# Casting the weights in the DMA, and storing their bf16 copies in the first pass

## The diff under test

The staging tiles and the casts by ScalarE and POOL are gone. POOL issues transfers that cast on the way from the fp32 or int32 tensor into the bf16 slot, for the first x tile too, which VectorE cast before. SyncE still issues the bf16 stores and loads. `g_last`, `u_last` and `d_last`, the last pass in which a chunk is cast, and in which it is stored, return 0 for all. The last down product takes 8 of its tiles from a new tile `fbuf`, of the size of `pst`.

```diff
-ACT_PRO = ("cq0 cq1 ek0 cq2 cq3 eq0 cq4 rc0.0 ...
+ACT_PRO = ("ek0 eq0 rc0.0 rc0.1 ek1 eq1 ...
 def g_last(m):
-    return 1 if m % 3 == 2 else 0
+    return 0
 def u_last(m):
-    return 2 + m % 3
+    return 0
 def d_last(i):
-    return 2 + i // 2 % 3
+    return 0
...
-    pst = sb("pst", 4 * 1024, I32)
+    fbuf = sb("fbuf", 8 * 1024, BF16)
...
+        def store_wq(i):
+            wq_landed(s, i // 3, i % 3)
+            s.dma_start(out=wq_s[i],
+                        in_=wq_buf[:, i % 3 * 2048:(i % 3 + 1) * 2048]).then_inc(
+                            st_wq[i % 3], 16)
...
                 if gu_cast(kind, M):
-                    for a in range(2):
-                        fill_p(TILE_NO[kind, M, a])
                     if gu_stored(kind, M):
-                        s.dma_start(out=src[m], in_=here).then_inc(st[m], 16)
+                        gu_landed(s, kind, M)
+                        s.dma_start(out=src[m], in_=here).then_inc(st[slot], 16)
...
+        def cast_x0():
+            for c in range(NCH):
+                g.dma_start(out=xy[0][:, c * DM:(c + 1) * DM],
+                            in_=x_in[0, c * 128:c * 128 + 128, :]).then_inc(
+                                s_x0[c], 16)
+        def cast_wq(i):
+            pr, t = divmod(i, 3)
+            if pr:
+                g.wait_ge((p_k, p_q, p_v)[t], pr)
+                wq_stored(g, i - 3)
+            g.dma_start(out=wq_buf[:, t * 2048:(t + 1) * 2048],
+                        in_=wq_in[i]).then_inc(c_wq[t], 16)
         def cast_gu(M):
...
                 if M >= 3:
                     g.wait_ge(used, 2 * (M - 2))
                     if gu_stored(kind, M - 3):
-                        g.wait_ge(st[(M - 3) % NCK], 16)
-                o = M % 3 * 2048 + a * 1024
-                cast(TILE_NO[kind, M, a], buf[:, o:o + 1024])
+                        gu_kept(g, kind, (M - 3) % NCK)
+                g.dma_start(out=buf[:, slot * 2048:(slot + 1) * 2048],
+                            in_=src[M % NCK]).then_inc(done[slot], 16)
+        def cast_ring(n):
+            if not is_cast(n):
+                return
+            kind, sg, h2, i = ring_source(n)
+            if n >= NR:
+                g.wait_ge(p_ring, n - NR + 1)
+                ring_stored(g, n - NR)
+            src = wo_in[h2 * NJ + i] if kind == "w" else wd_in[h2 * NCK + i]
+            g.dma_start(out=ring[:, n % NR * 1024:(n % NR + 1) * 1024],
+                        in_=src).then_inc(c_ring[n % NR], 16)
...
-        g.wait_ge(v_q, 2)
+        cast_x0()
+        for i in range(6):
+            cast_wq(i)
         cast_x(1)
+        for i in range(6, 9):
+            cast_wq(i)
+        for n in range(NR):
+            cast_ring(n)
+        for i in range(9, 12):
+            cast_wq(i)
         for M in range(3):
             cast_gu(M)
+        for n in range(NR, 2 * NR):
+            cast_ring(n)
```

More of the change, by code:

```diff
@@ L54 @@
          "g19 g20 g21 g22 g23")
[L55 to L59, removed]
+ACT_PRO = ("ek0 eq0 rc0.0 rc0.1 ek1 eq1 rc1.0 rc1.1 ek2 eq2 ex0 ex1 "
+           "rc2.0 rc2.1 ek3 eq3 ex2 ex3 rc3.0 rc3.1")
+ACT_CY = ("ek0 sqa0 eq0 sqa1 ey0 ey1 rc0.0 rc0.1 ey2 ey3 ek1 sqb0 eq1 sqb1 "
           "s0 s1 rc1.0 s2 rc1.1 s3 ek2 s4 s5 s6 s7 eq2 s8 s9 s10 rc2.0 ek3 "
@@ L87 @@
 FROM_NEXT = ("k", "v", "q", "den", "ek", "eq", "rc", "kphi", "sk", "kv", "sv",
-             "qphi", "dr", "stc", "nu", "of", "cq", "cwp", "wp", "tx",
+             "qphi", "dr", "stc", "nu", "of", "wp", "tx",
              "ex")
@@ L168, in ring_loads, with gu_stores, store_head, ring_stores @@
 def ring_loads(n):
-    return sum(not is_cast(k) for k in range(n % NR, n + 1, NR))
+    return 16 * sum(is_cast(k) == is_cast(n) for k in range(n % NR, n + 1, NR))
 def gu_loads(kind, M):
[L175 to L198, removed]
+    return 16 * sum(gu_cast(kind, k) == gu_cast(kind, M)
+                    for k in range(M % 3, M + 1, 3))
+def gu_stores(kind, M):
+    return 16 * sum(gu_stored(kind, k) for k in range(M % 3, M + 1, 3))
+def store_head(n):
+    return n - n % 2 if ring_source(n)[0] == "w" else n
+def ring_stores(n):
+    n = store_head(n)
+    return 16 * sum(is_stored(k) and store_head(k) == k
+                    for k in range(n % NR, n + 1, NR))
 def build_nc():
@@ L297, in f_tile @@
         if i < 8:
-            return pst[:, i * 512:i * 512 + 512].bitcast(BF16)
+            return fbuf[:, i * 1024:i * 1024 + 1024]
         if i < 16:
@@ L319, in build_nc @@
     s_x0 = [sem(f"s_x0{i}") for i in range(NCH)]
-    s_ast = [sem(f"s_ast{i}") for i in range(3)]
-    s_pst = [sem(f"s_pst{i}") for i in range(4)]
     s_xbf = [sem(f"s_xbf{i}") for i in range(NSG)]
@@ L328, in build_nc @@
     s_ring = [sem(f"s_ring{i}") for i in range(NR)]
+    c_wq = [sem(f"c_wq{i}") for i in range(3)]
+    c_wg = [sem(f"c_wg{i}") for i in range(3)]
+    c_wu = [sem(f"c_wu{i}") for i in range(3)]
+    c_ring = [sem(f"c_ring{i}") for i in range(NR)]
     s_out = sem("s_out")
@@ L331, in build_nc @@
     s_fin = sem("s_fin")
[L333 to L337, removed]
+    st_wq = [sem(f"st_wq{i}") for i in range(3)]
+    st_wg = [sem(f"st_wg{i}") for i in range(3)]
+    st_wu = [sem(f"st_wu{i}") for i in range(3)]
+    st_ring = [sem(f"st_ring{i}") for i in range(NR)]
     p_bc = sem("p_bc")
@@ L349, in build_nc @@
     p_f = sem("p_f")
-    g_cast = sem("g_cast")
-    a_cast = sem("a_cast")
     a_ex = sem("a_ex")
@@ L365, in build_nc @@
     a_rstb = sem("a_rstb")
-    v_x0 = sem("v_x0")
     v_ex = sem("v_ex")
@@ L389, in cvap, with ring_landed, gu_landed, wq_landed @@
         return cv_sb[0:parts, CV[name][0]:CV[name][0] + 1]
-    def ast(i):
-        return hbuf[:, i % 3 * 4096:i % 3 * 4096 + 4096].bitcast(F32)
-    def ring_stored(eng, n):
[L397 to L401, removed]
+    def ring_landed(eng, n):
+        eng.wait_ge((c_ring if is_cast(n) else s_ring)[n % NR], ring_loads(n))
+    def gu_landed(eng, kind, M):
+        if kind == "g":
+            done = c_wg if gu_cast(kind, M) else s_wg
+        else:
+            done = c_wu if gu_cast(kind, M) else s_wu
+        eng.wait_ge(done[M % 3], gu_loads(kind, M))
+    def wq_landed(eng, idx, t):
+        if idx < NPR:
+            eng.wait_ge(c_wq[t], 16 * (idx + 1))
+        else:
+            eng.wait_ge(s_wq[t], 16 * (idx - 3))
+    def wq_stored(eng, i):
+        eng.wait_ge(st_wq[i % 3], 16 * (i // 3 + 1))
+    def gu_kept(eng, kind, m):
+        M = (g_last(m) if kind == "g" else u_last(m)) * NCK + m
+        eng.wait_ge((st_wg if kind == "g" else st_wu)[m % 3],
+                    gu_stores(kind, M))
+    def ring_stored(eng, n):
+        if is_stored(n):
+            eng.wait_ge(st_ring[store_head(n) % NR], ring_stores(n))
+    def wo_kept(eng, i):
+        ring_stored(eng, w_step(0, i // NJ, i % NJ))
+    def wd_kept(eng, i):
+        ring_stored(eng, n_step(d_last(i), i // NCK, i % NCK))
     def x_t(sg):
@@ L427, in _, with store_wo @@
             s.dma_start(out=dst[:], in_=src).then_inc(s_const, 16)
[L429 to L474, removed]
+        def store_wq(i):
[3 more added lines that the diff above has]
+                            st_wq[i % 3], 16)
+        def store_wo(n):
+            for k in (n, n + 1):
+                ring_landed(s, k)
+            s.dma_start(
+                out=wo_s[n:n + 2].rearrange("s p f -> p s f"),
+                in_=ring[:, n % NR * 1024:(n % NR + 2) * 1024].rearrange(
+                    "p (s f) -> p s f", s=2)).then_inc(st_ring[n % NR], 16)
         def x_transpose(sg):
@@ L497, in load_wq @@
             i = 3 * (idx % NPR) + t
-            s.wait_ge(st_wq[i], 16)
+            wq_stored(s, i)
+            if idx == NPR:
+                wq_stored(s, 9 + t)
             s.wait_ge((p_k, p_q, p_v)[t], idx)
@@ L510, in load_gu @@
                 if gu_cast(kind, M):
-                    for a in range(2):
-                        fill_p(TILE_NO[kind, M, a])
                     if gu_stored(kind, M):
-                        s.dma_start(out=src[m], in_=here).then_inc(st[m], 16)
+                        gu_landed(s, kind, M)
+                        s.dma_start(out=src[m], in_=here).then_inc(st[slot], 16)
                 else:
-                    s.wait_ge(st[m], 16)
+                    gu_kept(s, kind, m)
                     if gu_stored(kind, M - 3):
-                        s.wait_ge(st[(M - 3) % NCK], 16)
+                        gu_kept(s, kind, (M - 3) % NCK)
                     s.wait_ge(used, 2 * (M - 2))
@@ L528, in load_ring @@
                     if i % 2 == 1:
-                        fill_a(12 + n // 2)
+                        store_wo(n - 1)
                     return
-                s.wait_ge(st_wo[i // 2], 16)
+                wo_kept(s, i)
             else:
@@ L534, in load_ring @@
                 if sg <= d_last(i):
-                    fill_p(TILE_NO["d", sg, i])
                     if sg == d_last(i):
+                        ring_landed(s, n)
```

(113 more changed lines are left out.)

## The program it belongs to

```python
q, k, v = split(x @ w_qkv); q = phi(q); k = phi(k)   # phi = elu + 1
kv = k * v
for d in (sigmoid(alpha), sigmoid(beta)):            # one decay per head
    run_kv, run_ks = decay_scan(kv, d), decay_scan(k, d)
    out_d = q * run_kv / clip(sum(q * run_ks), 1e-6)
x = layernorm(x + concat(out_f, out_s) @ w_out)
h = silu(x @ (w_gate / 127).T) * (x @ (w_up / 127).T)
x = layernorm(x + h @ (w_down / 127).T)
```

## Where the time went without the edit

| what | before |
|---|---|
| time, median of 3 (1717.52 to 1831.84) | 1718.9 us |
| span of the profiled execution (slowest core) | 1722.8 us |
| spans of the 8 cores | 1708.9 to 1722.8 us |
| busy: PE, DVE, ACT, POOL | 1607.4 (93%), 987.2, 725.7, 330.8 us |
| moved by DMA | 374.95 MB, mean 218 GB/s |
| share of the 16 DMA engines: hardware queue, software queue | 67.7%, 4.9% |
| HBM read, written | 320.93, 46.14 MB |

### One profiled run, no edit

One profiled execution on the slowest core, in us unless ns is written; L12 is line 12 of the kernel. 1 busy time (PEld: TensorE's weight loads), 2 busy tenths in 40 slices (PEclk: granted clock), 3 DMA queues, 4 the chain that ended last, 5 costly groups with the idle time before them and its releaser, 6 DMA issues.

```text
span 1722.8 us, 24013 instructions; the slowest of 8 cores (1708.9 to 1722.8 us)
## 1 busy us (share of the span) xinstructions
PE 1607.4 (93%) x7247; PEld 725.9 (42%) x7394; DVE 987.2 (57%) x1170; ACT 725.7 (42%) x823; POOL 330.8 (19%) x284
## 2 busy tenths in 40 slices
PE   5675699899999999999999999999999999999998
PEld 2232344344444444444444444444444444444443
DVE  3964777366774687466764657545864556612212
ACT  3662556134551265423561355421664245611412
POOL 0003164253442522242310411001100000000000
PEclk9888899899999999999999999999999999999999
DMA  8979699787997979878886968756655645354931
GB/s 246 258 223 300 208 241 285 253 239 234 282 280 241 268 241 261 249 239 279 238 238 198 267 193 248 207 183 198 208 153 179 168 149 183 123 159 124 288 126 49
DMA packets 173999, 374.95 MB, mean 218 GB/s; under 512 B 68403, under 2 KB 68404, under 8 KB 173876
## 3 DMA queue, kind: packets, MB, share of 16 engines
q1 hardware_dynamic: 165812, 351.40, 67.7%
q0 software_dynamic: 8064, 22.02, 4.9%
HBM read 320.93 MB, written 46.14 MB: 213 GB/s over the span
## 4 chain that ended last, share of the span: by engine, by line
PE 78%; DMA 8%; ACT 5%; issue 3%; SPq 3%; DVE 2%; POOL 1%; another core or an unknown queue 0%; ACTq 0%; DVEq 0%; POOLq 0%
PE C_ps L723 16%; PE D_ps L723 15%; PE A_ps L691 10%; PE D_ps L832 7%; PE C_ps L832 7%; PE C_ps L808 6%; PE D_ps L808 6%; PE B_ps L691 5%; DMA pst<-wu 3%; ACT junk L958 1%; SPq L490 1%; DMA wo_s<-ring 1%; DMA xy<-x 1%; PE B_ps L768 1%; ACT L995 1%
## 5 line engine op out<-in xcount | busy, mean ns | idle before, releaser
L723 PE MATMUL C_ps<-y1T,wg_buf 128*128 128x512 bf16 x1510 | 362.6, 381 | 11.1 <-ACT sgb L995 9.8
L723 PE MATMUL D_ps<-y1T,wu_buf 128*128 128x512 bf16 x1501 | 361.8, 381 | 3.8 <-POOL wu_buf L631 2.0
L1132 DVE TENSOR_TENSOR hbuf<-D_ps,sgb 128x512 bf16<-128x512 f32 x192 | 130.4, 682 | 202.0 <-PE D_ps L723 113.4
L995 ACT ACTIVATE sgb<-C_ps,cv_sb 128x512 bf16<-128x512 f32 x192 | 129.1, 687 | 250.6 <-PE C_ps L723 229.7
L723 PEld LDWEIGHTS C_ps<-y1T,wg_buf 128*128 128x128 bf16 x1536 | 149.9, 98 | 196.0 <-issue 19.6
L723 PEld LDWEIGHTS D_ps<-y1T,wu_buf 128*128 128x128 bf16 x1536 | 150.9, 98 | 185.5 <-issue 6.2
L958 ACT ACTIVATE junk<-work,stat 128x1024 bf16<-128x1024 f32 x60 | 68.8, 1147 | 362.2 <-DVE stat L1117 229.1
L691 PE MATMUL A_ps<-xT,wq_buf 128*128 128x512 bf16 x880 | 201.7, 379 | 0.8
L631 POOL CAST wu_buf<-pst 128x1024 bf16<-128x1024 int32 x96 | 131.7, 1394 | 332.2 <-PE D_ps L723 288.4
L832 PE MATMUL C_ps<-ring,hbuf 128*128 128x512 bf16 x609 | 183.3, 381 | 4.3 <-DMA ring<-wd_s 3.5
L832 PE MATMUL D_ps<-ring,hbuf 128*128 128x512 bf16 x614 | 184.3, 381 | 0.5
(11 more groups left out here) (138 smaller groups left out, 1522.9 us busy)
## 6 DMA issues: line engine op xcount, KB each, us to landing
pst<-wu SPq DMA_DIRECT2D x96, 512.0 KB, 7.9
pst<-wd SPq DMA_DIRECT2D x96, 512.0 KB, 5.4
wq_buf<-wq_s SPq DMA_DIRECT2D x84, 512.0 KB, 5.4
wg_buf<-wg_s SPq DMA_DIRECT2D x80, 512.0 KB, 4.9
ring<-wo_s SPq DMA_DIRECT2D x112, 256.0 KB, 3.2
wu_buf<-wu_s SPq DMA_DIRECT2D x48, 512.0 KB, 5.0
ring<-wd_s SPq DMA_DIRECT2D x72, 256.0 KB, 3.1
pst<-wg SPq DMA_DIRECT2D x32, 512.0 KB, 7.5
```

The costliest lines, as they stand in the source:

```text
L723: m = t.matmul(ps[:, U % 2 * 512:U % 2 * 512 + 512], wbuf[:, woff + ki * 128:woff + (ki + 1) * 128], y1T[:, ki * ST:(ki + 1) * ST], start= ...
L995: s.activation(sgb[U % 4][:], C_ps[:, U % 2 * 512:U % 2 * 512 + 512], AF.Silu, scale=cvap("inv127")).then_inc(a_sil, 1)
L1132: v.tensor_tensor(hbuf[:, a * ST:(a + 1) * ST], D_ps[:, U % 2 * 512:U % 2 * 512 + 512], sgb[U % 4][:], OP.mult).then_inc(v_h, 1)
```

## Forecast, written ahead of the run

TensorE was taken as nearly always busy from 400 us, with about 88 us idle before and DMA nearly full there. Sum: 1718.9 + 25 + 6 - 5 - 5 = 1740 us, range 1700 to 1790.

## Timing with the edit

The edit cost 0.95% of the run time.

The median went from 1719.9 to 1737.6 us (5 executions each, the lowest 1717.5 and 1735.0); the ratio is 1.0095, with a 95% interval of 1.0074 to 1.0116. In some executions of either kernel one die runs at a lower clock; those are left out of every ratio, and of every time given for an experiment. The profiled execution took 1735.0 us; its slowest core spans 1733.5 us, all eight 1714.1 to 1733.5 us. DMA moved 304.65 MB in place of 374.95, HBM reads fell from 320.93 to 281.09 MB, and POOL's busy time from 330.8 to 76.2 us.

The account below looks back on a forecast made before the run.

Parts of the forecast that it names:

- That the change acts mostly in the first 400 us: Whole kernel: TensorE is nearly always busy from 400 us, so the change acts mostly earlier, where about 88 us are idle.
- 5 forecast: From pass 1 on: about 38 MB fewer reads, for which TensorE hardly waits; 5 us gained.
- 25 us for the bytes of 14 MB more stores on full engines: Pass 0: added stores need about 46 us of all DMA engines; about half fits into gaps, 25 us lost.
- 6 us for slots that must be free and stored before they are filled: Down stage of pass 0: without staging, a slot must be free and stored before its reload starts; 6 us lost.
- 5 us from an earlier x tile: Next x tile: it may be asked for earlier, and its 19.7 us landing is on the chain of waits; 5 us gained.
- a term that the prediction put at nothing: Prologue: staging and ScalarE's casts are removed, but fill no engine; no gain of their own in the sum.
- The rival of slow landing: Prologue and pass 0: casts land as slowly as the x tile, stretching them by 65 us to 1784 us; slower overall 0.40.

## Review

### Why the time was foreseen and its reason only half

**The main cause.** The change made the kernel about 1% slower because the down stage of pass 0 took 65.0 us instead of 46.0. There a ring slot can't be filled again before its bf16 copy is stored, and SyncE, which issues the stores in one order, is held for 16.5 to 21.9 us (8.1 to 9.0 before) by four DMA transposes of y1 that stand in the middle of that stage. The refills with the last six of the 24 down chunks wait for stores behind the transposes; TensorE waited 8.5 us for these chunks in the mean of the cores. It waited another 4.7 us for the six chunks before them, cast just ahead of the transposes and beside them: down casts in flight beside them took 9.5 to 14.1 us to land (median by core), the others 6.9 to 8.6. Moving only these transposes behind the last down store brought the stage to 53.4 us and the kernel to 1718.8 and 1722.9 us, the time before. With 10 slots in place of 6, where no refill of the stage stands behind the transposes, the stage took 46.1 us. Of the 19.0 us, 11.6 went with the transposes moved, and 8.6 when the stores were taken from a fixed tile, so that no slot waited for one while the same bytes were stored; the two overlap. The 7.4 us that stayed with the transposes moved are short waits for down chunks, and with the down stores taken out of the stage 6.2 us stayed; what makes these up was not tried further.

**That the change acts mostly in the first 400 us**: right. From the gate stage of pass 1 on the kernel gained 2.6 us, for 5 forecast.

**25 us for the bytes of 14 MB more stores on full engines**: this is the step that failed. Early stores alone, with casts by ScalarE and POOL kept, cost a ratio of 1.0062, about 10.7 us in all, and that by their bytes or by their places in SyncE's order. With the change the gate and up stage of pass 0 grew by 3.1 us. The kernel with 10 slots stored the same 14 MB and lost nothing in the down stage, though its last stores went out near the stage's end or behind it; with the transposes moved, all 24 down stores stood in the stage, and it took 53.4 us. A DMA share of 0.9 to 1.0 told that packets were in flight, not that no more would fit: in that stage, on core 7, it was 1.12 at 200 GB/s with the change, and 1.11 at 214 GB/s with 10 slots, where TensorE waited for nothing.

**6 us for slots that must be free and stored before they are filled**: the right mechanism, mis-sized by 13 us, if all of the stage's 19.0 us are counted to it. The prediction gives no working for the 6 us. What it left out is whose queue issues the store and what stands ahead of it there, and that casts land late beside the transposes. On core 7 the four issues took 1.57, 2.99, 6.41 and 7.59 us, 19.0 us in all with the gaps, and the transposes landed in a median of 13.5 us; before the change the issues took 1.2 to 3.0 us, and the landing 4.2 us. The Trainium skill, page "DMA: Bandwidth & Descriptors", section "Issuing engines are not separate DMA queues", says that the time of a sequencer to start a transfer is usually small beside the transfer. This trace differs for transposes: an issue took about a third of the landing.

**5 us from an earlier x tile**: the casts of the second x tile start at 29.7 to 32.9 us instead of 59.0 to 60.9, yet TensorE begins the first w_out product only 2 us earlier (104 to 112 us, before 108 to 113). The product ends 11.1 us earlier, so 9 of these are gained inside it, from a term that the prediction put at nothing: it removed ScalarE's prologue casts and the staging, "none of which fills its engine". A share of busy time doesn't price a wait in an engine's order. Before the change a cast of w_out waited 13.8 to 15.1 us on every core for its staged load, ScalarE's next step for k stood behind it, VectorE behind that, and TensorE waited 15.2 us for VectorE in this product, in the mean; after it 2.3 us, and 3.4 us for ring slots. With early stores alone, which keep these casts, the wait stayed (15.0 us).

**The rival of slow landing** (1784 us if no turn of a slot hides behind its matmuls): it is real, but only where casts recur. Casts in the DMA with the stores left in later passes gave a ratio of 1.0328, with the time from pass 1 on 41 us longer than before. So the two halves of the change depend on each other: early stores alone +0.6%, casts alone +3.3%, both +0.95%, and early stores leave only one pass with casts.

**The total.** 1740 us was forecast and 1737.6 us measured, and that they are so near is luck in part: the errors of the terms cancel (19.0 us in the down stage for 6, 3.1 in gate and up of the 25, and 11.1 gained in the prologue for 5), and part of the loss has another source. The mean span of the cores rose by 6.4 us in the two profiled executions (1715.4 to 1721.8). That is low: the mean is 1724.8 us over the four executions of the change that are compared, and 1710.1 to 1714.7 us in 23 executions of the kernel before on three chips. In all four the slowest core was 6 or 7, and these two had a mean granted clock of 0.962 to 0.968, against 0.973 to 0.981 on the others; without them the slowest cores took 1725.1 to 1733.0 us, 1728.7 in the mean. A time exceeds the span of its slowest core by 1.5 us, so that would be about 1730.2, some 10 us over before in place of 17.7. With the transposes moved no such pair set the time, so of the 17 us between 1737.6 us and those two times not all is the stage. In the profiled execution, from 180 to 270 us, the granted clock was 0.81 on cores 6 and 7 and 0.98 on cores 0 and 5. On core 7:

```profile
core 7: us, PE busy (x) PEld busy (x) DVE busy (x) ACT busy (x) POOL busy (x), PEclk, DMA share, GB/s
100.00:200.00 100.00, 83.69 (x344) 35.67 (x343) 62.24 (x75) 37.28 (x43) 6.34 (x12) 0.79 0.77 193
200.00:300.00 100.00, 99.27 (x398) 41.86 (x396) 54.35 (x56) 51.05 (x53) 10.58 (x20) 0.86 0.97 192
```

TensorE is busy for 99.27 us there and completes 398 matmuls, where core 0 completes 426 in 93.30 us. Two cores with such a clock were seen in executions of the kernel before on other chips too (0.966 to 0.969), so whether the change brings it is left open.

### What to carry to other kernels

Staging tiles and slots are one depth of buffer: the change took 4 of 10 places away, and with 10 slots the loss was gone. But depth alone doesn't tell it, for with 8 slots the stage still took 63.5 us. Count which refills wait for something that stands behind a long issue: six with 6 slots, two with 8, none with 10. When a slot's release comes to depend on a store, look up on whose queue the store stands and what is ahead of it; moving four issues brought the kernel back to its time before. A DMA share near 1 doesn't price more bytes, and a low busy share doesn't price a step that others wait for in order: look at the waits.

### What the runs showed of the hardware

Four DMA transposes of 128 x 1024 bf16 held SyncE for 8.1 to 9.0 us beside plain loads of weights, for 8.1 to 9.4 us with the early stores beside them too, for 16.5 to 21.9 us beside casting transfers and stores, for 18.4 to 23.7 us beside casting transfers with no down stores, and for 5.5 us behind the last of both. So the slow ones are those beside casting transfers; why was not tried. The casts are slowed too: with the change, down casts in flight beside the transposes took 9.5 to 14.1 us to land (median by core), the others 6.9 to 8.6, and with the transposes moved 6.9 to 7.8.

Behind a wait of some 7 us the granted clock was lower: in the down stage with the change the mean was 0.90 on core 7, against 1.00 before, and the first pairs of matmuls behind the wait took 1.01 and 0.85 us, where pairs at full clock take 0.43 us: the lower of the clock's two levels (1.2 and 2.4 GHz). TensorE's busy time in the stage rose from 46.0 to 50.2 us for the same matmuls, so of the 20 us on that core 15.7 were waits and about 4 were this.
